# Layer 1's strided table copies issued piece by piece as raw gathers proceed, 12 raw rows for 13, and 80 rows of natural tiles first in layer 2 for 64

### Which function is being tuned?

```python
h = relu(layernorm(x))
h = batchnorm(h, g0, b0)
for W1, b1, gamma, beta, W2, b2 in layers:                     # two layers
    agg = segment_sum(h[src], dst, num_segments=n)             # the gather and the sum
    h = h + agg
    h = relu(batchnorm(h @ W1 + b1, gamma, beta))
    h = relu(h @ W2 + b2)
out = x + h
```

### Which lines change?

Three things. The strided copies of layer 1 are made in the group order of layer 2 (217 pieces for 31 copies, the same bytes), behind the load of W1a and the vectors, and piece n is issued only when `raw_done` has reached n * 160 // 217. `RAWS` is 12, so 192 raw gathers remain and row 12 becomes a sorted row of layer 1. As there are then 48 raw groups and 49 pairs of blocks, two pairs are transposed and measured behind each of the first 24 groups, and the last pair behind the 25th. `TWICE` is 80.

```diff
-RAWS = 13
+RAWS = 12
...
+PAIRS_BESIDE = 2
+COPIES_UNTIL = RAW_TILES - 2 * RAW
...
-TWICE = 64
+TWICE = 80
...
-assert RAW_GROUPS >= NPAIR and RAW % RAW_GROUP == 0 and 0 < LAST_EDGES <= P and 4 * SORT + RAW_INSIDE * DP <= RING * DP
+assert PAIRS_BESIDE * RAW_GROUPS >= NPAIR and RAW % RAW_GROUP == 0 and 0 < LAST_EDGES <= P and 4 * SORT + RAW_INSIDE * DP <= RING * DP
...
+        def pairs_beside(n):
+            return range(min(PAIRS_BESIDE * n, NPAIR), min(PAIRS_BESIDE * (n + 1), NPAIR))
...
-        COPIES = 16 * sum(1 for _ in copies_of_blocks(tables[0], 0, NB))
         GROUP_COPIES = 16 * sum(1 for _ in copies_of_blocks(tables[0], 0, GROUP))
+        COPIES = GROUPS * GROUP_COPIES
...
-            for to, of in copies_of_blocks(tables[0], 0, NB):
-                sp.dma_start(to, of).then_inc(copies_stored, 16)
             sp.dma_start(w_a[0][:, :, :], W1a.rearrange("(k p) f -> p k f", p=P)).then_inc(consts_loaded, 16)
             for i, v in enumerate((g0, b0, b1a, g1, bt1, b2a, g2, bt2)):
                 sp.dma_start(vec[:, i, :], v.rearrange("(k p) -> p k", p=P),
                              allow_slow_non_contiguous=True).then_inc(consts_loaded, 16)
 
+            copies = [(to, of) for i in range(GROUPS) for to, of in copies_of_blocks(tables[0], i * GROUP, (i + 1) * GROUP)]
+            for n, (to, of) in enumerate(copies):
+                beside_tile = n * COPIES_UNTIL // len(copies)
+                if beside_tile:
+                    sp.wait_ge(raw_done, beside_tile)
+                sp.dma_start(to, of).then_inc(copies_stored, 16)
             sp.wait_ge(raw_merged, 1)
...
-                if n < NPAIR:
-                    transpose_pair(n)
+                for q in pairs_beside(n):
+                    transpose_pair(q)
...
-                if n < NPAIR:
-                    measure_pair(n)
+                for q in pairs_beside(n):
+                    measure_pair(q)
```

### What does the profiler show before the change?

The page is one execution under the profiler, slowest core; times in us unless marked ns, Lnnn a source line. Parts: engine busy times, 40 slices in busy tenths (PEclk is TensorE's granted clock), DMA queues, the critical chain, the costliest instruction groups (busy, mean ns, idle before and its releaser), DMA issues.

```text
span 2855.4 us, 30180 instructions
## 1 busy us (share of the span) xinstructions
PE 2405.8 (84%) x10217; PEld 1831.1 (64%) x10217; DVE 1711.3 (60%) x3292; ACT 543.0 (19%) x1582; POOL 1872.0 (66%) x1889
## 2 busy tenths in 40 slices
PE   1465777799999999999998665699999999899879
PEld 1132444578877777777776443588888876777667
DVE  5999994565555454555546577255555554544459
ACT  8953445600000000000007511000000000000028
POOL 3068887677777777777760376577777777777720
PEclk8775667899999999999998899899999999999989
DMA  9399963688888888888875999888888888888868
GB/s 304 148 285 295 314 189 97 190 267 256 255 255 253 253 253 252 256 256 254 253 222 201 337 344 336 270 288 282 288 282 287 282 256 254 254 253 253 251 195 271
DMA packets 306286, 734.62 MB, mean 257 GB/s; under 512 B 38406, under 2 KB 180626, under 8 KB 306126
## 3 DMA queue, kind: packets, MB, share of 16 engines
q0 software_dynamic: 149088, 551.37, 61.5%
q1 hardware_dynamic: 157038, 181.24, 20.5%
HBM read 579.87 MB, written 152.59 MB: 257 GB/s over the span
## 4 chain that ended last, share of the span: by engine, by line
PE 47%; DMA 25%; POOL 11%; SPq 7%; issue 5%; DVE 3%; ACT 2%; DVEq 0%; POOLq 0%
PE agg_ps L810 32%; DMA rows<-node_rows,src_all 22%; SPq L601 6%; POOL rows L683 6%; PE mm_ps L935 6%; PE mm_ps L852 5%; DMA raw_more<-node_rows,src_all 3%; POOL rows L668 3%; PE mm_ps L856 2%; POOL raw_more L668 2%; ACT acc L980 2%; PE agg_ps L764 1%; DVE work L1271 1%; DVE work L1274 1%; PE tr_ps L835 0%
## 5 line engine op out<-in xcount | busy, mean ns | idle before, releaser
L683 POOL DMA_INDIRECT rows<-node_rows,src_all x1656 | 1565.8, 946 | 668.4 <-issue 341.5
L810 PE MATMUL agg_ps<-rows,work 128*128 128x256 f32 (+1 forms) x7038 | 1645.0, 387 | 204.1 <-DMA rows<-node_rows,src_all 172.3
L810 PEld LDWEIGHTS agg_ps<-rows,work 128*128 128x128 f32 x7038 | 1299.2, 191 | 523.3 <-issue 167.1
L1507 DVE SCALAR_TENSOR_TENSOR acc<-agg_ps,in_first,acc 128x256 f32 (+1 forms) x271 | 131.4, 485 | 985.1 <-PE agg_ps L810 878.4
L1011 ACT ACTIVATE bn_root<-bn_var 128x2 f32<-128x2 f32 x3 | 0.6, 203 | 1913.3 <-DVE bn_var L1139 1913.3
L668 POOL DMA_INDIRECT rows<-node_rows,src_all x114 | 157.0, 1378 | 164.0 <-DMA node_rows<-acc 129.6
L1459 DVE TENSOR_TENSOR work<-lane_code,lane_ps 128x1024 f32<-128x1024 f32 (+1 forms) x207 | 233.6, 1128 | 1.1 <-issue 1.1
L935 PE MATMUL mm_ps<-early,work 128*128 128x256 f32 x784 | 175.6, 388 | 19.7 <-ACT work L1088 11.4
L935 PEld LDWEIGHTS mm_ps<-early,work 128*128 128x128 f32 x784 | 140.6, 194 | 55.3 <-issue 23.5
L1468 DVE TENSOR_TENSOR work<-lane_code,lane_ps 128x640 f32<-128x640 f32 x207 | 168.5, 814 | 0.0
L1088 ACT ACTIVATE work<-acc,bn_shift,bn_scale 128x128 f32<-128x128 f32 x392 | 166.8, 485 | 3.3 <-DVE bn_shift L1150 2.8
(11 more groups left out here) (254 smaller groups left out, 1736.1 us busy)
## 6 DMA issues: line engine op xcount, KB each, us to landing
rows<-node_rows,src_all POOLq DMA_INDIRECT x1770, 4.3
node_rows<-acc SPq DMA_DIRECT2D x27, 910.0 KB, 4.2
node_rows<-acc SPq DMA_DIRECT2D x57, 260.0 KB, 5.9
node_rows<-acc SPq DMA_DIRECT2D x7, 1820.0 KB, 25.9
acc<-in_x SPq DMA_DIRECT2D x13, 896.0 KB, 11.2
rows<-in_x SPq DMA_DIRECT2D x13, 896.0 KB, 7.4
out<-acc SPq DMA_DIRECT2D x13, 896.0 KB
node_rows<-acc SPq DMA_DIRECT2D x29, 390.0 KB, 5.8
```

What stands on the lines that cost most here:

```text
L683: pool.indirect_dma_start(tile_rows(k, 0, ROWS_OF[t] * DP), None, tables[layer][0:NPOS if t >= LAST_STRIDED else TABLE, :], bass.IndirectO ...
L810: mm = pe.matmul(bank[:, 0:width], hot[:, unit * P:(unit + 1) * P], tile_rows(k, row, width), start=(start and n == 0), stop=(stop and n = ...
L1507: dve.scalar_tensor_tensor(to, sums, lanes[:, g:g + 1], to, ALU.mult, ALU.add).then_inc(sums_added, 1)
```

### How fast was the old version?

| | us |
|---|---|
| median of 3 runs (2855.53 to 2859.95) | 2856.21 |
| the profiled execution | 2857.19 |
| its span, first to last instruction | 2855.4 |

### What happened to the run time?

Run time went down by 1.2%.

| | us |
|---|---|
| before, median of 4 runs (2855.53 to 2859.95) | 2857.45 |
| after, median of 4 runs (2821.06 to 2825.61) | 2823.68 |
| after, the profiled execution | 2821.06 |
| its span | 2819.3 |

The ratio is 0.9875, with a 95% interval of 0.9864 to 0.9887: 1.25% faster, and by the interval 32 to 39 us. The medians themselves lie 33.8 us apart. The two profiled executions lie 36.1 us apart, which is the sum as it was worked out. Lines are numbered as in each kernel's own file: the sorted gather is L692 in the kernel after, L683 in the kernel before.

A forecast was written before the change was run, and what follows sets the result against it. POOL, issuing gathers without pause, was taken as the bound. Gains of 10.0 us (raw rows) and 26.1 us (layer 2), others 0, sum to 36.1; 2857.19 less that is 2821.1, so median 2820, range 2813 to 2831.

The forecast's parts named there:

- the sum: Whole kernel: 10.0 us from 12 raw rows plus 26.1 us from layer 2, 36.1 us gained.
- The bound: Layer 1's walk: POOL issues without a pause, 1.25 us a gather, so the walk lasts as long as its number of gathers.
- 12 raw rows: Raw stage: 16 gathers fewer start the walk 20.0 us earlier, the added sorted row costs 10.0; net gain 10.0 us.
- Two pairs a group: Raw stage, PE: one pair more behind 24 of 48 groups costs 0, at most 6 us.
- the bound of 6 us: Raw stage: most that doubled pairs could cost, PE running 1.9 us over in each 20 for some 66 us.
- Rival (c): Raw stage: PE is late through two pairs at half clock and the ping-pong with ACT; time 2826; chance 0.07.
- Layer 1's copies: Raw stage: issuing the copies in pieces costs 0; the last is issued about 447, 50 us before the walk wants them.
- Rival (b): Raw stage: copies slowed the raw gathers; 28 gathers at 1.6 for 2.4 us save 22 more, time 2798; chance 0.04.
- Rival (d): Start of layer 1's walk: pieces land late, each us after 498.85 lost, slower by some 175 us; chance 0.04.
- Layer 2: Wait for layer 2's copies: 32 gathers, 40.0 us, move ahead of it; strided tiles start at 1814.4, gain 26.1 us.
- Rival (a): Layer 2: copies are slower beside more gathers, landing 19 us later; gain 21.5 us, time 2825 or 2830; chance 0.12.
- PE in the strided stage: Layer 2's strided phase: PE at 7.1 us a row against POOL's 7.5 doesn't take over, though only 5% are spare.

The follow-up runs named there:

- 12 raw rows alone: Kernel before with 12 raw rows for 13 and two pairs behind each of the first 24 groups, copies whole, 64 rows: 2845.65 us against 2854.51.
- the 80 rows alone: Kernel before with 80 rows of natural tiles first instead of 64, nothing else: 2829.54 us against 2854.51.
- the pieces alone: Kernel before with layer 1's strided copies issued in 217 pieces as raw gathers proceed; 13 raw rows, one pair, 64 rows: 2854.11 us against 2854.51.
- the idle DVE: Kernel after with DVE made to wait, behind its first sort, until 80 raw tiles are summed: 2855.55 us, one execution.
- the late pieces: Kernel after with layer 1's pieces begun only when raw tile 96 of 192 is summed, spread to tile 191: 2872.31 us, one execution.

### Why was the prediction right, point by point?

**The bound.** Right. After, POOL issues without pause again, and the walks of every kernel here last 1.25 us for each gather and what POOL waits beyond the bare gap, to 1.5 us.

**12 raw rows.** Right. Forecast 484.8, 498.85 and 1478; measured 484.48, 499.08 and 1478.33. Alone it gives 8.9 us where 10.0 were worked out, and 10 for the next row. That the lists were ready 25 us earlier was the cover on which this rested: DVE waits 30.5 us after the change, and with 10 rows nothing is left of it.

**Two pairs a group.** The value taken, 0, was right, its working was not: it let a pair cost PE 0.7 to 1.7 us, and nothing near that showed. The window that it used, 340 to 360, is too short to tell (same columns as the earlier trace rows, 12 raw rows alone, with full copies):

```profile
340.00:360.00 20.00, 13.15 (x45) 7.48 (x44) 19.73 (x17) 10.44 (x36) 16.13 (x13) 0.80 1.07 313
```

Against the earlier trace rows that is less busy time for more records, but the kernel with nothing but the 80 rows, whose code is the same as before in this stage, has 12.39 us for 35 records there, at a granted clock of 0.71. The 16.35 us at 0.50 were one execution's. Besides, the doubled transposes end at 354. The 60 us ahead of it tell more: first the kernel before, then the 80 rows alone, then 12 raw rows alone.

```profile
280.00:340.00 60.00, 43.45 (x111) 23.74 (x112) 59.15 (x51) 25.83 (x83) 48.73 (x38) 0.64 1.08 314
280.00:340.00 60.00, 42.45 (x115) 24.91 (x116) 59.15 (x51) 25.86 (x83) 48.72 (x38) 0.66 1.08 303
280.00:340.00 60.00, 41.74 (x148) 27.52 (x148) 59.15 (x51) 33.98 (x119) 48.73 (x38) 0.77 1.08 311
```

The 38 gathers are 9.5 groups, for which 7 to 16 us more were due. PE has 33 to 37 more records, no more busy time, and a higher granted clock. The durations of records at half clock were carried over to a stretch that does not stay at half clock, so the bound of 6 us was too wide. Rival (c) falls with it: no wait of POOL for a raw sum (L773) is over 0.3 us, and one pair a group was not faster.

**Layer 1's copies.** Right: 0. The queue ends at 446.27 where 447 was expected. (33 gathers at 1.6 us, counted back from 484.8, are 432 and not 437, which would only add to the cover.)

```profile
162.12 284.15 SPq L593 DMA_DIRECT2D node_rows<-acc  x217
```

Rival (b), that thinner traffic speeds up the gathers, fell twice, by the pieces alone and by the idle DVE. The Trainium skill (SBUF — State Buffer, Who interferes with whom) says that DMA traffic never contends with an engine; the trace agrees, with 28 gathers and 59.77 us of POOL at both shares. Rival (d) is a real mechanism with the price given to it, shown by the late pieces; the change stays 50 us clear of it. The Trainium skill (DMA: Bandwidth & Descriptors, Anatomy of one DMA) has a fixed 2 us for each DMA, fitted on DMAs issued from GpSimd. For these pieces, issued from SP, it isn't paid one by one: the late ones took 0.94 us each.

**Layer 2.** Right. In the time of the kernel before, 9.0 us are to be added, so the strided gathers start at 1813.9 where I took 1814.4, a gain of 26.6 for 26.1. Rival (a) falls with it. Of the two estimates for the copies, 34.3 + 2 us from the bytes and 41.2 from the spacing, the measured 38.6 lies in the middle. That the landing came within 0.5 us of 1814.4 is in part luck, as it moves by 5 us from kernel to kernel with the same 80 rows. With 72 rows, where the same rate was used again, the wait was 12.56 us for 13 to 14.

**PE in the strided stage.** It didn't take over. From the first strided gather on, a stretch that the strided tiles of the 80 rows fill, it is busy 570.53 of 597 us, and POOL has issued 478 gathers, 1.25 us each:

```profile
1803.00:2400.00 597.00, 570.53 (x2620) 481.61 (x2621) 325.86 (x655) 5.69 (x14) 451.06 (x478) 1.00 0.88 284
```

**The median.** Forecast 2820, measured 2823.68. The profiled execution fits to 0.1 us, and that is luck in part. Against the profile before, 9.0 us are gained up to the first gather of layer 2 where the sum has 10.0, 26.6 in the walk of layer 2 where it has 26.1, and 0.5 behind the last gather where it has nothing. The other stages differ by more than this from execution to execution: from the last gather of layer 1 to the first of layer 2 it is 125.2 us before, 126.0 after and 122.4 with the pieces alone, behind the last gather 116.4, 115.9 and 113.3 (96 rows), in stages that none of these kernels changes. What sets them was not looked for. Between the medians 33.8 us are gained, 2.3 less than the sum, and the median before, taken over four runs, lies 1.2 us above the one that I used; together that is nearly all of the miss of 3.7. I took 1.0 us off for the step from profile to median, but the profiled execution after was the fastest of four, 2.6 us under their median.

### What carries over to other kernels?

When one queue issues without a pause, count what it issues and look only at its waits; the chain of waits names whoever ends late, not who sets the pace. Work that is moved into a wait gains that wait less what it delays the thing waited for, and once the two ends meet, more of it gives nothing. The 217 pieces, most of the code changed, gave nothing that could be measured, because nobody waited for the copies. Before a stage is shortened, look for what ends next: one row further still gave 10 us, the row after that nothing clear.

### What was not expected of the hardware?

- How long a gather's issue takes goes with DVE's instructions beside it. Beside the sort's instructions of 1.22 us on 1,024 columns it is 0.95 or 1.98 us, 1.6 us a gather on the mean with the gap; beside 2.29 us ones on 2,048 columns it is mostly 2.0 to 2.7; beside a scan of 4.42 us it is 4.09; with DVE idle it is 0.95. In the walks DVE works too, and gathers take 0.946; there its instructions with two tensor inputs read one of them from PSUM. That this is why was not tried.
- More records cost PE hardly more busy time. The kernel with one pair a group and the kernel after differ in nothing else: from 280 to 340 PE has 111 records in 38.33 us at a granted clock of 0.67, and 153 in 40.04 us at 0.75. The four profiles with one pair (before, the 80 rows alone, the pieces alone, one pair a group) have 0.64 to 0.67 there, six with two pairs 0.74 to 0.79.
